# State-space stage of a four-layer tower: more factor buffers, and all second-factor products on GpSimd

## The edit

The first factor gets a third buffer, laid over `yT` (first written in the layer norm behind the stage). The second factor gets four: its old two and two more over the front 16 KB of the tables `TAB`. GpSimd makes all eight second factors; VectorE's work per chunk is the first factor alone. The waits follow the number of buffers, and TensorE waits for both factors in every chunk.

```diff
-E2_POOL = (0, 1, 2, 3, 4, 5)
...
+    over_tab = [view(big, 4 * HC * P * n, [HC, P])[0] for n in range(2)]
...
+    over_y = yT[:].rearrange("p k t -> p (k t)")[:, 0:HC * P].rearrange("p (h l) -> p h l", h=HC)
+    E_RING = (E[:, 0], E[:, 1], over_y)
+    E2_RING = (E2[:, 0], E2[:, 1], *over_tab)
...
-        return engine.tensor_tensor((E, E2)[n][:, c % 2].rearrange("p h (k m) -> p h k m", k=8),
+        slots_ = (E_RING, E2_RING)[n]
+        return engine.tensor_tensor(slots_[c % len(slots_)].rearrange("p h (k m) -> p h k m", k=8),
...
# GpSimd
-        for n, c in enumerate(E2_POOL):
-            if c >= 2:
-                pool.wait_ge(sem["s4d_mm"], c - 1)
+        for c in range(L // HC):
+            if c >= len(E2_RING):
+                pool.wait_ge(sem["s4d_mm"], c - len(E2_RING) + 1)
             position_factors(pool, c, 1, P2s).then_inc(sem["e2_pool"], 1)
...
# VectorE
-            if c >= 2:
-                v.wait_ge(sem["s4d_mm"], c - 1)
-            last = position_factors(v, c, 0)
-            if c not in E2_POOL:
-                last = position_factors(v, c, 1)
-            last.then_inc(sem["e_ready"], 1)
+            if c >= len(E_RING):
+                v.wait_ge(sem["s4d_mm"], c - len(E_RING) + 1)
+            position_factors(v, c, 0).then_inc(sem["e_ready"], 1)
...
# TensorE
-            if c in E2_POOL:
-                pe.wait_ge(sem["e2_pool"], E2_POOL.index(c) + 1)
+            pe.wait_ge(sem["e2_pool"], c + 1)
...
-                pe.matmul(out, g1, E[:, c % 2, h], start=True, stop=False)
-                last = pe.matmul(out, g2, E2[:, c % 2, h], start=False, stop=True)
+                pe.matmul(out, g1, E_RING[c % len(E_RING)][:, h], start=True, stop=False)
+                last = pe.matmul(out, g2, E2_RING[c % len(E2_RING)][:, h], start=False, stop=True)
```

## The computation

```python
dtA = A * dt[:, None]
Cc = Bc[None, :, :] * Cc                    # Cc from the input x, [16, 128 features, 64 states]
Cc = Cc * (jnp.exp(dtA) - 1.0) / A
V = jnp.exp(dtA[:, :, None] * ell)          # ell = 0 .. 1023
K = 2.0 * jnp.einsum('chn,hnl->chl', Cc, V).real
...
h = concatenate([cls_tok, K])               # then layernorm, attention, feed-forward ...
```

## Where the time went without the edit

| | us |
|---|---|
| median of 3 runs (lowest to highest) | 580.3 (577.34 to 580.79) |
| the profiled execution's own time | 581.68 |
| its span, slowest core (all cores) | 580.1 (570.9 to 580.1) |
| PE busy | 459.3 (79%) |
| DVE busy | 454.1 (78%) |
| POOL busy | 258.9 (45%) |
| ACT busy | 182.8 (32%) |

### One profiled run, no edit

The page is one execution under the profiler, slowest core; times in us unless marked ns, Lnnn a source line. Parts: engine busy times, 40 slices in busy tenths (PEclk is TensorE's granted clock), DMA queues, the critical chain, the costliest instruction groups (busy, mean ns, idle before and its releaser), DMA issues.

```text
span 580.1 us, 10392 instructions; the slowest of 8 cores (570.9 to 580.1 us)
## 1 busy us (share of the span) xinstructions
PE 459.3 (79%) x3054; PEld 381.5 (66%) x3054; DVE 454.1 (78%) x842; ACT 182.8 (32%) x396; POOL 258.9 (45%) x342
## 2 busy tenths in 40 slices
PE   0158757988999999887985898896899257989877
PEld 0146646877888888875874776684677235878645
DVE  4987778989788888887988689899289966377741
ACT  3744220543333333321322443342210107122210
POOL 3754801666644444443884456556636820000000
PEclk9975977997888888875899799999799875899989
DMA  6500001477988787753781478676617000000001
GB/s 158 191 0 1 4 1 36 119 241 227 237 208 186 182 182 182 182 129 110 253 230 61 125 228 242 208 235 212 218 39 206 24 1 1 2 2 1 2 24 50
DMA packets 37685, 71.62 MB, mean 123 GB/s; under 512 B 19968, under 2 KB 21248, under 8 KB 37632
## 3 DMA queue, kind: packets, MB, share of 16 engines
q1 hardware_dynamic: 37632, 70.98, 44.2%
HBM read 65.72 MB, written 1.05 MB: 115 GB/s over the span
## 4 chain that ended last, share of the span: by engine, by line
PE 41%; DVE 21%; DVEq 11%; DMA 9%; issue 9%; ACT 5%; POOL 4%; SPq 0%; ACTq 0%; POOLq 0%
PE ps L1491 22%; DMA quant<-wd 6%; DVEq L773 5%; PE ps L1811 4%; DVE quant L283 3%; DVE quant L287 3%; PE ps L1609 3%; PE ps L1633 3%; DMA quant<-wgu 2%; PE ps L1471 2%; POOL mx_weights L544 2%; PE ps L1620 1%; POOL quant L682 1%; DVE mx_weights L544 1%; DVE quant L1131 1%
## 5 line engine op out<-in xcount | busy, mean ns | idle before, releaser
L682 POOL TENSOR_TENSOR quant<-quant 128x1024 f32<-128x1024 f32 (+1 forms) x67 | 123.8, 1847 | 9.9
L1491 PE MATMUL ps<-yT_t,ring 128*128 128x257 f32 x416 | 107.8, 421 | 2.8 <-DVE hT_t L1031 2.1
L1491 PEld LDWEIGHTS ps<-yT_t,ring 128*128 128x128 f32 x416 | 86.8, 213 | 17.6 <-issue 3.9
L287 DVE TENSOR_REDUCE quant<-quant 128x32 f32<-128x1024 f32 (+1 forms) x67 | 78.6, 1174 | 3.4 <-DMA quant<-wd 1.5
L274 POOL TENSOR_SCALAR quant<-quant 128x32 int32<-128x32 int32 (+1 forms) x67 | 22.3, 333 | 127.2 <-DVE quant L269 126.2
L1491 PE MATMUL ps<-pz,ring 128*128 128x257 f32 (+1 forms) x208 | 55.9, 412 | 12.3 <-DVE pz L1095 6.3
L788 DVE TENSOR_TENSOR mx_weights<-quant,ps 128x1024 bf16<-128x1024 fp8e4 (+2 forms) x59 | 60.1, 1030 | 5.0 <-issue 0.4
L283 DVE TENSOR_SCALAR quant<-quant 128x1024 fp8e4<-128x1024 f32 (+3 forms) x81 | 60.4, 747 | 2.6 <-POOL quant L682 1.4
L1491 PE MATMUL ps<-mx_weights,ring 128*128 128x257 f32 x224 | 56.9, 411 | 1.4 <-DVE mx_weights L994 1.4
L1491 PEld LDWEIGHTS ps<-pz,ring 128*128 128x128 f32 (+1 forms) x208 | 41.1, 204 | 23.7 <-issue 17.4
L1491 PEld LDWEIGHTS ps<-mx_weights,ring 128*128 128x128 f32 x224 | 45.1, 207 | 8.6 <-issue 1.7
(11 more groups left out here) (251 smaller groups left out, 860.2 us busy)
## 6 DMA issues: line engine op xcount, KB each, us to landing
quant<-wgu SPq DMA_DIRECT2D x43, 512.0 KB, 4.9
quant<-wd SPq DMA_DIRECT2D x16, 512.0 KB, 5.1
ring<-v SPq DMA_DIRECT2D x12, 512.0 KB, 6.3
ring<-wv SPq DMA_DIRECT2D x8, 512.0 KB, 11.3
ring<-wq SPq DMA_DIRECT2D x8, 512.0 KB, 5.6
ring<-wk SPq DMA_DIRECT2D x8, 512.0 KB, 5.6
ring<-wo SPq DMA_DIRECT2D x8, 512.0 KB, 5.3
ring<-wl SPq DMA_DIRECT2D x8, 512.0 KB, 6.0
```

The lines of the kernel that those rows point to most:

```text
L287: return v.tensor_reduce(amax, x, AX.X, ALU.max, apply_absolute_value=True)
L682: pool.tensor_tensor(x, x, per_group(inverse), ALU.mult).then_inc(sem["q_scaled"], 1)
L1491: last = pe.matmul(unit_bank(kind, m)[0:rows_, 0:T], lhs(k), rhs(k), start=k == ks[0], stop=k == ks[-1])
```

## Expected

The prediction took the second factor to set the state-space stage's pace; 10.3 us from an earlier last chunk and a tail perhaps 1 us shorter were taken as 10.8 us: 580.3 - 10.8 = 569.5 us, range 566 to 574.

## On the chip

The edit saved 1.1% of the run time.

| | us |
|---|---|
| median after, 19 runs (lowest to highest) | 576.0 (569.92 to 581.99) |
| median before, 19 runs | 581.15 (575.67 to 586.21) |
| ratio to before, 95% interval | 0.9893 (0.9866 to 0.9919) |
| the profiled execution's own time, and its span | 573.51, 572.0 |
| PE, DVE, POOL busy | 453.6, 450.1, 266.7 |

The ratio compares only executions in which neither die ran long at a low clock (of the 19 after, 13, with a median of 574.49 us). The kernel is faster by 1.07%, or 6.2 us of 581.15 (4.7 to 7.8 by the interval). The prediction was 10.8 us, a time of 569.5 in a range of 566 to 574: the direction held, the size did not.

A forecast was written before the change was run, and what follows sets the result against it.

The forecast's parts named there:

- GpSimd's eight products run from 39.45 to 70.5 us without a wait: State-space stage, second factors: with four buffers GpSimd makes all eight back to back, 3.88 us each, ending at 70.5 us.
- VectorE, with eight first factors and small reductions, is ahead of GpSimd: State-space stage: VectorE keeps eight first factors, 18 us, plus small reductions, and so stays ahead of GpSimd's second factors.
- the double products of chunks 6 and 7: Kernel before, last two chunks: VectorE makes both products of each (4.48 us) after waiting for a buffer, from 70.84 and 76.28 us.
- The last chunk starts at 70.7 us: State-space stage, TensorE: the last chunk was to start at about 70.7 us instead of 81.01, 10.3 us less.
- The tail behind the last chunk is about 1 us shorter: From last chunk to column means: unchanged, perhaps 1 us shorter because TensorE, less interrupted, meets that chunk at the higher clock.
- VectorE and GpSimd may slow each other: State-space stage, where both now run side by side: slowing each other might eat into the gain; no size given.
- Nothing behind the stage gives the time back: After the state-space stage: nothing is tied to an absolute time; the rival, later stages returning nearly everything, gave about 578 us.
- The granted clock may fall where the matmuls are packed closer: TensorE: the same matmuls in less time might lose granted clock later and eat into the gain; no size given.

## Review

### Why the prediction came out too large

The main cause of the outcome: the change lets GpSimd make all eight second factors without a wait, and takes the last two off VectorE; the last chunk then starts 6.3 us sooner in the mean (73.9 us instead of 80.2) and the kernel is 6.2 us shorter. It falls short of the 10.8 us forecast because a loop over VectorE, ScalarE and TensorE, hidden before, then sets the pace: VectorE's next first factor stands behind a sum, the sum behind ScalarE's squares, and these behind the matmuls of two chunks earlier. On seven of the eight cores the loop also ran at a lower granted clock. With VectorE's sums moved one chunk later, and nothing else changed, the kernel was 11.0 us faster than the kernel before (8.6 to 13.3; ratio 0.981).

Point by point:

- *GpSimd's eight products run from 39.45 to 70.5 us without a wait.* Right: 39.47 to 70.23.
- *VectorE, with eight first factors and small reductions, is ahead of GpSimd.* This is the step that failed. The prediction added up VectorE's busy time (18 us of factors) and not the waits in its order of work. It also took the double products of chunks 6 and 7 before to wait for a buffer; their rows, at 70.84 and 76.28 us, have no idle time ahead of them: they follow straight on VectorE's sums, the first of which waited 0.49 us for squares. After the factor of chunk 3 VectorE stood idle 3.12 us on the slowest core, waiting for squares that ScalarE makes two chunks late, while the buffer for its next factor was free. The wait could be read in the profile before (2.53 us on its slowest core, 2.53 to 3.17 on the eight), but there TensorE waited for GpSimd's products in chunks 3 to 5 and for VectorE's double products in 6 and 7, and that hid it. It is shown from both of its ends: with the sums one chunk later the last chunk started at 70.5 us in the mean, and with the squares one chunk sooner, the sums left in place, at 70.8; the kernel was then 11.0 and 11.2 us faster than before.
- *The last chunk starts at 70.7 us.* It started at 71.98 to 75.66. With the loop broken, by the sums moved, it started at 70.26 to 71.20, so the sum itself was sound but for that one step. With the sums moved the last chunk started 9.7 us sooner than before in the mean, and with the change 6.3, where the prediction, from the slowest core, had 10.3.
- *The tail behind the last chunk is about 1 us shorter.* Right, and the rows agree with the reason given, the higher clock: from the last chunk to the column means 7.9 us in the mean before and 7.0 after. Before, the six cores whose clock between 77 and 84 us was 0.52 to 0.77 took 8.0 to 8.4 us, and the two at 0.90 and 1.00 took 6.8.
- *VectorE and GpSimd may slow each other.* They did not: a GpSimd product took 3877 ns where it had taken 3882, and 3916 on the slowest core of the kernel with the sums moved. The Trainium skill, page "SBUF — State Buffer", section "SBUF: two separate sides", says that the two engines exclude each other only where VectorE's operation is in a two-port mode or has two SBUF inputs; the first factor reads one input from PSUM, and the trace agrees.
- *Nothing behind the stage gives the time back.* Right in every kernel run, within the intervals: 7.3 us saved at the column means and 6.2 in the time with the change, 10.9 and 11.0 with the sums moved, 11.3 and 11.2 with the squares made sooner, 5.0 and 4.2 with all second factors on GpSimd but only two buffers each, 1.9 and 1.9 with the added buffers but VectorE still making the second factors of chunks 6 and 7.
- *The granted clock may fall where the matmuls are packed closer.* It did fall: to 0.71 to 0.83 between 60 and 70 us on seven of eight cores, where before all stood at 1.00. That the closer packing is the reason is not shown: with the sums moved the matmuls were packed closer still, and every core stood at 1.00 there. The core at 1.00 throughout started its last chunk at 71.98, 1.4 us behind 70.5, the mean with the sums moved; three cores at 0.81 started it at 72.7 in the mean, 2.2 behind; and four cores that fell to 0.50 for 3 to 4 us, around the end of TensorE's wait ahead of chunk 4, at 75.3, 4.7 behind (three of these had also begun chunk 2 some 2 us later). The loop passes a slow chunk on, since TensorE's time is a part of it. With the sums moved, where the clock had been low between 50 and 60 us (0.76 on two cores) the last chunk still started by 71.20. On the core where the clock was full the loop alone cost 1.4 us; how the rest divides between the loop and the clock, and why the clock fell on seven cores and not on the eighth, stays open.

That an engine takes its instructions in the order written shows in the idle VectorE: the factor of chunk 4 had its buffer and stayed behind the sum. The Trainium skill, page "TensorE: Matmul & The Clock Gate", section "Architectural detail: the array is 16× 32×32, not 1× 128×128", calls the queues of ScalarE and VectorE strictly first in, first out; the trace agrees.

### What to carry to other kernels

When a change takes the slowest engine's wait away, do not compare the others by busy time: walk each one's instructions in order and ask of each what it waits for, and how many rounds of the loop lie in between. A bookkeeping step (here a sum that nobody needs until the end) placed ahead of a pacing step ties the pipeline to its own tail; move it one round later, or its input one round sooner, and the loop opens. More buffers do not help against such an order: VectorE stood idle here with its next buffer free.

### What the runs showed of the hardware

- Four cores (2 to 5) of the changed kernel show a granted clock of 0.81, on cores 3, 4 and 5 in both stretches from 60 to 77 us, and a chunk's matmuls there run evenly at neither of the two levels: 64.83 to 67.19 us (2.4 us) on core 3, where the last chunk of the kernel with all second factors on GpSimd and two buffers took 2.0 us at 1.00.
- GpSimd's eight products span 30.76 us, 3.845 us each from start to start, while the reported duration of one is 3877 ns, so the eight would overlap a little if taken at their word. The Trainium skill, page "Perfetto Trace Analysis", section "GPSIMD Engine Instruction", advises the spacing over the reported duration; here the two differ by under 1%.
